# Fp16 node products for the later layers of a graph network, and its first layer's products interleaved with the building of the adjacency matrix

### What does this kernel compute?

```python
def _edge_conv(x, src, dst, W, b):          # three layers, each followed by relu
    xi, xj = x[dst], x[src]
    m = jnp.concatenate([xi, xj - xi], axis=-1) @ W + b
    s = jax.ops.segment_sum(m, dst, num_segments=N)
    cnt = jax.ops.segment_sum(jnp.ones(...), dst, num_segments=N)
    return s / jnp.maximum(cnt, 1.0)[:, None]
# graph part: concat([x, h1, h2, h3]) @ Wf + bf
# attention part: layernorm_gamma(softmax(q) @ (softmax(k)^T v) @ Wout, gamma)
x = x + graph(xn) + attention(xn)
x = x + scan(layernorm(x))
```

### Which lines change?

- In layers 1 and 2 the node and own products are made of fp16 parts. The activations leave ScalarE scaled by a power of two, as an fp16 value and, through VectorE (`h_rests`), an fp16 rest; `split_weights` does the same for the weights on VectorE. Each fp32 matmul becomes three fp16 matmuls of the same columns. The scale is taken back in the instructions that read the result.
- The tiles of layers 1 to 3 use four PSUM banks instead of two.
- The first layer's node products stay fp32, but are placed, with their ScalarE and VectorE parts, between the blocks of the `AT` building. The attention's last normalization moves from VectorE to GpSimd and ScalarE, and its addition to `X` becomes a third fp32 matmul of each of these tiles (identity times `att`, 256 columns).
- A layer's own products for its first chunk come before that chunk's aggregation, in all three layers.

```diff
+        def y_bank(l, t):
+            return ps[t % 2] if l == 0 else ps[(0, 1, 6, 7)[t % 4]]
+        def tiles_ahead(n):
+            return [t for t in range(NT) if n % SU == 0 and t * (NU // SU) // NT == n // SU]
...
@@ gpsimd @@
+            for t in range(NT):
+                pool.wait_ge(S["att_stats"], t + 1)
+                nc.gpsimd.tensor_scalar(att[:, t, :], att[:, t, :], stat[:, t, 0:1], None, ALU.subtract) \
+                    .then_inc(S["att_n"], 1)
+                pool.wait_ge(S["att_n"], 2 * t + 1)
+                nc.gpsimd.tensor_tensor(att[:, t, :], att[:, t, :], gam, ALU.mult).then_inc(S["att_n"], 1)
...
@@ scalar @@
+            scale_attention(0)
+            scale_attention(1)
+            for n in range(NU):
+                for t in tiles_ahead(n):
+                    first_part(0, t)
+                    if t + 2 < NT:
+                        scale_attention(t + 2)
+                act.wait_ge(S["counts_done"], n + 1)
...
-                        nc.scalar.activation(hT[:, k, c0:min(c0 + w, NP)], tmp[:, k, 0:min(w, NP - c0)],
-                                             ACT.Relu).then_inc(S["h_done"], 1)
+                        nc.scalar.activation(h16[:, k, c, 1, :], tmp[:, k, :], ACT.Relu,
+                                             scale=h_scale_f[:, l + 1, 0:1])
+                        nc.scalar.activation(tmp[:, k, :], tmp[:, k, :], ACT.Relu,
+                                             scale=h_scale_f[:, l + 1, 0:1]).then_inc(S["h_hi"], 1)
...
@@ vector @@
+            def split_weights(l):
+                dve.wait_ge(S["wf_loaded", l], 16)
+                for raw, parts in ((Wcat[:, l % 2], Wcat16[l % 2]), (Wd[:, l % 2], Wd16[l % 2])):
+                    n = raw.shape[2]
+                    vals = rounded[:, 0:KH * n].rearrange("p (k n) -> p k n", k=KH)
+                    step(nc.vector.tensor_copy(vals, raw))
+                    for k in range(KH):
+                        step(nc.vector.tensor_tensor(parts[:, k, 0, :], raw[:, k, :], vals[:, k, :], ALU.subtract))
+                    step(nc.vector.tensor_copy(parts[:, :, 1, :], vals))
+                nc.vector.nop().then_inc(S["w_split"], 1)
...
-            for t in range(NT + 1):
-                if t < NT:
-                    nc.vector.scalar_tensor_tensor(out=att[:, t, :], in0=att[:, t, :], scalar=stat[:, t, 0:1],
-                                                   in1=gam, op0=ALU.subtract, op1=ALU.mult) \
-                        .then_inc(S["att_n"], 1)
-                if t:
-                    dve.wait_ge(S["att_n"], t)
-                    nc.vector.scalar_tensor_tensor(out=X[:, t - 1, :], in0=att[:, t - 1, :],
-                                                   scalar=rstd[:, t - 1:t], in1=X[:, t - 1, :],
-                                                   op0=ALU.mult, op1=ALU.add).then_inc(S["att_added"], 1)
-                    second_part(0, t - 1)
+            def h_rests(l, c):
+                for k in range(KH):
+                    dve.wait_ge(S["h_hi"], (l * NC + c) * KH + k + 1)
+                    nc.vector.tensor_tensor(h16[:, k, c, 0, :], tmp[:, k, :], h16[:, k, c, 1, :], ALU.subtract) \
+                        .then_inc(S["h_done"], 1)
...
@@ -951,6 +1011,11 @@ (behind the two one-hot instructions of block n)
+                if n:
+                    for t in tiles_ahead((n - 1) * SU):
+                        second_part(0, t)
...
@@ tensor @@
+            def y_tile(l, t):
+                n = l * NT + t
+                if l and t * P % CW == 0:
+                    pe.wait_ge(S["h_done"], ((l - 1) * NC + t * P // CW + 1) * KH)
+                if l:
+                    pe.wait_ge(S["cat_added"], max(n - 3, NT))
+                elif t >= 2:
+                    pe.wait_ge(S["cat_added"], t - 1)
+                if l == 0:
+                    pe.wait_ge(S["att_scaled"], t + 1)
+                    for k in range(KH):
+                        nc.tensor.matmul(ps[t % 2][:, :], hT[:, k, col(t)], Wcat[:, 0, k, :],
+                                         start=(k == 0), stop=False, skip_group_check=True)
+                    ins = nc.tensor.matmul(ps[t % 2][:, D:2 * D], ident[:, :], att[:, t, :], start=False, stop=True,
+                                           skip_group_check=True)
+                elif l < LAYERS:
+                    c, j = divmod(t * P, CW)
+                    for k in range(KH):
+                        for h_part, w_part in ((1, 1), (1, 0), (0, 1)):
+                            ins = nc.tensor.matmul(y_bank(l, t)[:, :], h16[:, k, c, h_part, j:j + P],
+                                                   Wcat16[l % 2][:, k, w_part, :],
+                                                   start=(k == 0 and h_part == w_part),
+                                                   stop=(k == KH - 1 and h_part == 0))
...
             for n in range(NU):
+                for t in tiles_ahead(n):
+                    y_tile(0, t)
                 if n % SU == 0:
                     pe.wait_ge(S["hot_ready"], 2 * (n // SU + 1))
...
+            def own_products(l, c):
+                c0, w = CHUNKS[c]
+                m = l * len(CHUNKS) + c
+                if m:
+                    pe.wait_ge(S["t2_done"], m * KH)
+                else:
+                    pe.wait_ge(S["some_done"], NC)
+                for k in range(KH):
+                    for h in range(KH):
+                        if l == 0:
+                            ins = nc.tensor.matmul(ps[4 + k][:, 0:w], Wd[:, l % 2, h, col(k)],
+                                                   hT[:, h, c0:c0 + w], start=(h == 0), stop=(h == KH - 1))
+                            continue
+                        for w_part, h_part in ((1, 1), (1, 0), (0, 1)):
+                            ins = nc.tensor.matmul(ps[4 + k][:, 0:w], Wd16[l % 2][:, h, w_part, col(k)],
+                                                   h16[:, h, c, h_part, 0:w], ...)
...
+                pe.wait_ge(S["wd_done"], l + 1)
+                own_products(l, 0)
                 pe.wait_ge(S["y_lo"], (l + 1) * NT)
-                pe.wait_ge(S["wd_done"], l + 1)
                 for c, (c0, w) in enumerate(CHUNKS):
...
+                    if c:
+                        own_products(l, c)
```

More of the change, by code:

```diff
@@ L131, in graph_layer_kernel @@
         expo = sb("expo", [P, 1], I32)
+        h_scale = sb("h_scale", [P, LAYERS, 2], I32)
+        h_scale_f = h_scale[:, :, :].bitcast(F32)
+        y_scale = sb("y_scale", [P, LAYERS], F32)
         counted = sb("counted", [P, 2], F32)
@@ L144, in graph_layer_kernel @@
         wout = early(KH * D).rearrange("p (k n) -> p k n", k=KH)
-        gam = early(D)
+        gam = tmp[:, 1, 0:D]
         bfb = early(D)
@@ L163, in graph_layer_kernel @@
         xn = early(2 * D).rearrange("p (b n) -> p b n", b=2)
-        att = kraw
+        att = yp32[:, 0:NT * D].rearrange("p (t n) -> p t n", t=NT)
         cut2 = [0]
@@ L218, in weight_part @@
             return words[:, i * u_words:(i + 1) * u_words].bitcast(FP16).rearrange("p (k n) -> p k n", k=KH)
+        h16 = hT[:, :, :].rearrange("p k n -> p (k n)").bitcast(FP16) \
+            .rearrange("p (k c q n) -> p k c q n", k=KH, q=2, n=CW)
+        Wcat16 = [Wcat[:, b, :, :].rearrange("p k n -> p (k n)").bitcast(FP16)
+                  .rearrange("p (k q n) -> p k q n", k=KH, q=2) for b in range(2)]
+        Wd16 = [Wd[:, b, :, :].rearrange("p k n -> p (k n)").bitcast(FP16)
+                .rearrange("p (k q n) -> p k q n", k=KH, q=2) for b in range(2)]
+        rounded = squares[:, :].bitcast(FP16)
         Uhi = [weight_part(wc0, i) for i in range(3)]
@@ L266, in graph_layer_kernel @@
         wd_done y_done y_hi y_lo cat_added agg_done u_done t1_done t2_done t3_done h_done
-        mean2_done norm_ready norm_sum scale_ready
+        mean2_done norm_ready norm_sum scale_ready h_hi w_split
         std2_done rstd2_done x2_stat xn2_ready xt2_done xt2_copied
@@ L278, in graph_layer_kernel @@
                 S[n_, l_] = sem(f"{n_}{l_}")
-            for n_ in ("wcat_loaded", "wf_loaded", "wd_loaded"):
+            for n_ in ("w_loaded", "wf_loaded"):
                 S[n_, l_] = sem(f"{n_}{l_}")
@@ L380, in _ @@
                     sp.dma_start(Wcat[:, l % 2, :, 0:D], Ws[l][D:2 * D, :].rearrange("(k p) n -> p k n", p=P)) \
-                        .then_inc(S["wcat_loaded", l], 16)
+                        .then_inc(S["w_loaded", l], 16)
                 sp.dma_start(Wcat[:, l % 2, :, D:2 * D],
@@ L388, in _ @@
                     sp.dma_start(Wd[:, l % 2, :, :], Ws[l][0:D, :].rearrange("(k p) n -> p k n", p=P)) \
-                        .then_inc(S["wd_loaded", l], 16)
-            sp.wait_ge(S["norm_ready"], LAYERS)
+                        .then_inc(S["w_loaded", l], 16)
+            sp.wait_ge(S["w_split"], LAYERS - 1)
             for g, u in enumerate((U_i, U_c, U_o)):
@@ L557, in _, with first_part, scale_attention @@
```

(108 more changed lines are left out.)

5 lines of the change are left out of this document (4 added, 1 removed).

### What did one profiled run look like?

How to read it: one execution, slowest core, us unless ns; L and a number is a source line. 1 busy time by engine, 2 the same in 40 slices (tenths; PEclk the granted TensorE clock), 3 DMA queues, 4 the chain that set the end, 5 groups by cost and what they waited for, 6 DMA issues and landing times.

```text
span 1342.2 us, 38478 instructions
## 1 busy us (share of the span) xinstructions
PE 1147.3 (85%) x13655; PEld 771.3 (57%) x13655; DVE 822.4 (61%) x2667; ACT 419.9 (31%) x1687; POOL 25.5 (2%) x47
## 2 busy tenths in 40 slices
PE   4878886689999999999988888557988999799996
PEld 2446644554444444344455666446877888688884
DVE  5657789984433132412286777666777777777775
ACT  2214435730012001201035555443333333333331
POOL 1004000000000000000000000000000000000000
PEclk9988996569999999999988888655555555555555
DMA  7000000000000000000000000000000000000002
GB/s 203 1 1 0 1 0 17 1 1 0 1 8 9 0 8 1 0 0 9 8 24 1 0 0 0 1 1 1 0 1 3 0 0 0 2 2 0 0 0 78
DMA packets 14755, 12.97 MB, mean 10 GB/s; under 512 B 2168, under 2 KB 14428, under 8 KB 14684
## 3 DMA queue, kind: packets, MB, share of 16 engines
q1 hardware_dynamic: 14684, 11.99, 3.0%
HBM read 9.43 MB, written 2.56 MB: 9 GB/s over the span
## 4 chain that ended last, share of the span: by engine, by line
PE 48%; DVE 31%; ACT 13%; issue 7%; DVEq 1%; DMA 0%; ACTq 0%
PE bank L1387 19%; PE bank L1202 9%; DVE Yp L1114 8%; PE bank L1479 6%; DVE Yp L1124 6%; DVE rz L950 5%; ACT Yp L634 5%; ACT Yp L629 4%; PE bank L1407 4%; PE bank L1438 3%; ACT Yp L627 2%; PE bank L1456 1%; PE bank L1287 1%; DVE Yp L1129 1%; DVE AT L1083 1%
## 5 line engine op out<-in xcount | busy, mean ns | idle before, releaser
L1387 PE MATMUL bank<-AT,Yp 128*128 (+2 forms) x1200 | 258.2, 377 | 2.4 <-DVE Yp L910 2.4
L1479 PE MATMUL bank<-Yp,rz 128*128 128x32 f16 x3744 | 155.0, 187 | 92.4 <-DVE Yp L1129 50.2
L1456 PE MATMUL bank<-AT,ident_h 128*128 (+1 forms) x1878 | 203.2, 225 | 1.2 <-DVE AT L1083 1.2
L1479 PEld LDWEIGHTS bank<-Yp,rz 128*128 128x128 f16 x3744 | 123.6, 103 | 135.2 <-DVE Yp L1129 71.7
L1387 PEld LDWEIGHTS bank<-AT,Yp 128*128 (+1 forms) x1200 | 117.5, 98 | 144.4 <-issue 10.6
L1114 DVE TENSOR_TENSOR_SCAN Yp<-Yp 128x128 f32<-128x128 f32 x312 | 132.6, 425 | 93.9 <-ACT Yp L629 90.1
L1465 PE MATMUL bank<-Yp,rz 128*128 (+1 forms) x4800 | 175.7, 189 | 0.0
L1456 PEld LDWEIGHTS bank<-AT,ident_h 128*128 128x128 f16 x1878 | 150.7, 105 | 19.3 <-issue 1.4
L1465 PEld LDWEIGHTS bank<-Yp,rz 128*128 128x128 f16 x4800 | 156.7, 105 | 6.2
L627 ACT ACTIVATE Yp<-bank 128x64 f32<-128x64 f32 x312 | 70.7, 227 | 208.5 <-PE bank L1479 208.4
L1029 DVE SCALAR_TENSOR_TENSOR tmp<-bank,scale,rz 128x512 f32<-128x512 f32 (+1 forms) x30 | 20.9, 738 | 187.2 <-PE bank L1387 187.2
(11 more groups left out here) (201 smaller groups left out, 1195.1 us busy)
## 6 DMA issues: line engine op xcount, KB each, us to landing
out<-X SPq DMA_DIRECT2D x4, 512.0 KB
X<-in_x SPq DMA_DIRECT2D x3, 640.0 KB, 5.8
Wcat<-in_L_gnn_Wf SPq DMA_DIRECT2D x4, 256.0 KB, 4.1
AT<-in_L_mix_Wqkv SPq DMA_DIRECT2D x1, 768.0 KB, 8.6
Wcat<-in_L_gnn_W SPq DMA_DIRECT2D x3, 256.0 KB, 4.8
Wd<-in_L_gnn_W SPq DMA_DIRECT2D x3, 256.0 KB, 5.3
AT<-in_src SPq DMA_DIRECT2D x1, 640.0 KB
AT<-in_dst SPq DMA_DIRECT2D x1, 640.0 KB
```

The costliest lines, as they stand in the source:

```text
L1387: ins = nc.tensor.matmul(ps[base + k][:, 0:w], lhs, rhs, start=start and part == 0, stop=stop and part == 1)
L1456: nc.tensor.matmul(ps[2 * g + u % 2][:, 0:GW], ident_h[:, :], part, start=q == 0, stop=False, skip_group_check=True)
L1479: ins = nc.tensor.matmul(bank[:, o:o + CH], Vhi[:, k, col(b)], chunks(new_h[u % 2], 1, shift)[:, k], start=False, stop=k == KH - 1, skip_g ...
```

### How long did it take before?

| | before |
|---|---|
| time, median of 3 (lowest to highest) | 1344.66 us (1343.63 to 1344.82) |
| profiled execution, own time and span | 1343.88 us, 1342.2 us |
| mean granted clock of TensorE, share of full speed | 0.762 |
| busy share of the span: TensorE matmul, weight load | 85%, 57% |
| busy share: VectorE, ScalarE, GpSimd | 61%, 31%, 2% |
| chain that ended last, by engine | PE 48%, DVE 31%, ACT 13%, issue 7% |
| of it the aggregation (L1387), node products (L1202) | 19%, 9% |
| of it the one-hot rows (L950), own products (L1407) | 5%, 4% |

### What was predicted before the run?

TensorE was taken to pace layers 1 and 2, VectorE the merged layer-0 stage. The terms -17.6 - 8.4 - 10.6 + 6 = -30.6 us gave 1314 us, 8 in 10 between 1301 and 1334.

### What happened to the run time?

Run time went down by 2.6%.

| | before | after |
|---|---|---|
| time, median (lowest to highest) | 1344.14 us (1341.9 to 1344.82, 4 runs) | 1308.67 us (1305.74 to 1311.28, 4 runs) |
| profiled execution, own time and span | 1343.88 us, 1342.2 us | 1305.74 us, 1304.1 us |
| mean granted clock of TensorE | 0.762 | 0.778 |

The changed kernel takes 0.9738 of the time of before, 95% interval 0.9712 to 0.9765: 35.2 us less by the ratio. The forecast was 1314 us, with a range of 1301 to 1334 us, so the measured time lies inside the range. The runs after spread over 5.5 us and the profiled one is the fastest of them, so the spans differ by a little more, 38.1 us.

What follows compares the result with a forecast made beforehand.

Steps and rivals of the forecast that it cites:

- fp16 parts: Layers 1 and 2: three fp16 matmuls replace each fp32 one; -17.6 us over 40 node tiles, -8.4 us over ten chunks' own products.
- The own products ahead in layers 1 and 2: Hides TensorE's 1.2 us wait for the last tile's fp16 rest; first tiles wait about as long for split activations: zero together.
- The wait at the first tiles: Layers 1 and 2: first tiles wait for split activations about as long as the 1.2 us hidden.
- The merged stage: Layer 0's node stage (32.6 us) and one-hot stage (73.4 us) merge, VectorE pacing: -32.6 + 18 + 4 = -10.6 us.
- the 20 x 0.9 = 18 us for the tiles on VectorE: Merged stage of layer 0: the node tiles add 18 us to VectorE's 73.4 us of work.
- the 4 us for stalls: Merged stage of layer 0: allowance of 4 us for stalls between the engines.
- The own products ahead in layer 0: Placed ahead, they wait for the bounds, ending at 294.3, where the aggregation began at about 288.2: +6 us.
- The feared slow path: Merged stage: fp32 tiles at half clock give TensorE 134 us of work, +28 instead of -10.6, about 1353 us; thought unlikely.
- GpSimd's new work during the attention: During the attention, GpSimd's added work may slow VectorE by a few microseconds.

### Why the prediction came true, and where its terms were off

The forecast was 1314 us, 8 in 10 between 1301 and 1334; measured were 1308.67 us, 35 us below the kernel before. Two causes make the kernel faster. Products of layers 1 and 2 are made of fp16 parts: with those layers put back in fp32 the kernel loses 23.1 us. And the first layer's node tiles run on TensorE while VectorE writes the one-hot rows, with the attention's normalization taken off VectorE: the degree sums, the first work behind that stage, start 21.0 us earlier in the profile; with the tiles taken out from under the one-hot rows again the kernel loses 33.7 us, with the normalization back on VectorE 17.9 us. A third part, a layer's first own products put ahead of its aggregation, works against them and costs 10.9 us. The mechanisms of the forecast were right; that the sum came as close as 5 us is partly luck, because two of its terms were wrong by 10.4 and 3.9 us in opposite directions.

**fp16 parts, forecast -26 us in two layers: right.** Layers 1 and 2 are TensorE's: it is busy 33.6 of 35.7 us in the node stage of the kernel before. There four 512-column fp32 matmuls take 3.43 us, 0.86 us each, and one in fp16 takes 0.216 us, a ratio of 4.0, so three in place of one save a quarter. The two layers became 12.6 and 12.4 us shorter; undoing the fp16 parts alone gave 138.2 instead of 126.5 us for layer 1. By parts, in layer 1: the node products with the wait behind them went from 36.8 to 26.8 us, the own products of the five chunks from 16.9 to 12.75 us, and 1.6 us were lost at a new gap. The Trainium skill (FP8 and Floating Point Precision, TensorE Precision Notes) lists true fp32 as four passes through the array; by that rule, the trace agrees, with the ratio of 4.0.

**The own products ahead in layers 1 and 2, forecast zero (a wait of 1.2 us hidden, another as long brought in): about right in sum, with another counterweight.** With the own products put back behind the aggregation layer 1 took 126.1 instead of 126.5 us. The hidden wait for the last fp16 rest is 1.27 us. What eats it is a wait that the forecast didn't see: the second chunk's aggregation waits until VectorE has read the first chunk's, which used to happen behind the own products and now leaves 1.6 us open (296.67 to 298.28 in layer 0, likewise in the others). The wait at the first tiles, which the forecast had named as the counterweight, is 0.7 us, and at the same place of the kernel before TensorE waited 0.9 us, so it is no new cost. By the code the second chunk is written to other PSUM banks than the first, so that wait may be stricter than it has to be; no run loosened it.

**The merged stage, forecast -10.6 us: right in mechanism, too small by half.** The start of the degree sums moved from 285.93 to 264.89 us. The model was right: VectorE paces the stage. Putting the normalization back on VectorE cost 17.9 us, though it took matmuls off TensorE. Three terms of the sum were mis-sized. The first is the 20 x 0.9 = 18 us for the tiles on VectorE, taken from busy times; the timeline of the changed kernel (start us, us, instruction) shows that these durations overlap:

```profile
200.49 0.48 DVE L972 SCALAR_TENSOR_TENSOR Yp<-bank,y_scale,Yp 128x256 f16<-128x256 f32 x1
200.88 0.42 DVE L984 TENSOR_TENSOR X<-X,bank 128x256 f32<-128x256 f32 x1
201.21 0.91 DVE L1010 TENSOR_TENSOR rz<-iota_u,pair_u 128x1440 f16<-128x1440 f16 x1
```

From the first to the one-hot row is 0.72 us, and the whole stage, from the first one-hot row at 174.8 to 263.3 us, holds 15.1 us beside the 73.4 of one-hot rows: 2.9 us less than forecast. The second is the 4 us for stalls, which weren't needed: VectorE is busy 87.3 of 87.8 us. The third is the start: VectorE begins the one-hot rows at 174.8 us, not at 178.0 where the forecast let the stage begin. Of these 3.2 us, 1.9 are the normalization that stood there (from 176.1 us in the kernel before) and is no longer VectorE's; the other 1.3 us are an earlier end of the attention. Together the three are 10.1 of the 10.4 us. The 1.3 us are not safely an effect of the change: in the four profiled runs that keep this stage as it is the one-hot rows begin between 173.4 and 176.8 us, and the degree sums 90.0 to 90.1 us later each time.

**The own products ahead in layer 0, forecast +6 us: right cause, too small.** Between the degree sums and the end of layer 0 the changed kernel loses 9.9 us. 6.2 us are an idle wait for VectorE's bounds, because two of the five degree sums lie in the PSUM banks that the own products write. The other terms were missed: behind that idle stretch, which shows a granted clock of 0.50, the own products took 5.97 us instead of 3.43 (+2.5 us), and the gap behind the first chunk is +1.6 us; the first aggregation no longer starts at the lower clock, -0.7 us. With the degree sums in other banks and the order kept, the own products took 3.70 us and the stretch 105.5 us (the kernel 1299.64 us); with the order of before the stretch took 104.8 us (the kernel 1296.5 us). The code waits for the bounds of all five chunks, where two free the banks; the second of these ends at about 269.8 us and the own products start at 273.4, so waiting for two alone might have won back some 3.6 us. That is an estimate from the timeline; no run tried it.

**The feared slow path (+28 us with the fp32 tiles at the half clock): didn't come.** The granted clock in the merged stage was 0.98, full speed or 2.4 GHz nearly throughout, where it had been 0.53 with count matmuls alone, near 1.2 GHz. With the tiles taken out of the stage again it fell back to 0.53. The Trainium skill (TensorE: Matmul & The Clock Gate, What's actually happening) says that throttled is the default and activity releases it; the trace agrees, since the same count matmuls ran at either clock by what stood between them.

**GpSimd's new work during the attention, feared at a few microseconds: about half a microsecond, as the two engines mostly took turns.** GpSimd was busy 32.2 us between 124 and 175.5 us, and VectorE's instruction there with both inputs in SBUF kept its 408 ns. That is no proof that the engines don't disturb each other: by the timeline not one of its 20 executions overlaps with an instruction of GpSimd, which waits for VectorE's statistics of the tile (one runs from 167.32 to 167.73 us, GpSimd works up to 167.09 and again from 167.92 us). Where the two do meet, VectorE is slower. The second one-hot instruction of the changed kernel, at 175.7 us, runs beside GpSimd's last multiplication and takes 1.87 us; in the run with the normalization on VectorE no such instruction takes more than 1.36 us. And in the kernel before, VectorE's 20 subtractions of 128x256 fp32 from 98.5 us on (L844) take 403 ns at the least and 943 ns in the median, while GpSimd adds rows of the same shape (L455) from 99.1 to 116.1 us:

```profile
L844 DVE TENSOR_TENSOR AT<-AT x20: 403/943/947, 98.5 to 114.6; 128x256 f32<-128x256 f32 x19, 68x256 f32<-68x256 f32 x1
L455 POOL TENSOR_TENSOR X<-X,AT x20: 714/904/910, 99.1 to 115.2; 128x256 f32<-128x256 f32 x20
L1010 DVE TENSOR_TENSOR rz<-iota_a,pair_a x35: 1347/1356/1873, 175.7 to 261.5; 128x2304 f16<-128x2304 f16 x35
```

The Trainium skill (Perfetto Trace Analysis, Optimizing Scalar/DVE Operations) warns that the two share an SBUF port, so that moving work from VectorE to GpSimd might not help. These rows agree with the warning, and the move paid all the same, because almost none of GpSimd's new work fell beside such an instruction.

The errors of the two layer-0 terms, -10.4 and +3.9 us, partly cancel, and with about +1 us from layers 1 and 2 (24.9 us gained where 26 were forecast) that brings the time from 1314 to near 1309. Either error alone would have left the forecast inside its range, at about 1304 or 1318 us. Another -2.1 us stands in the last stretch of the profiled run, where nothing was changed but the banks; in the run with the own products behind the aggregation this stretch is 1297.4 - 624.04 = 673.4 us, as before, so it is taken for variation between runs.

**The two halves of the merged stage need each other.** With the interleaving but the normalization on VectorE the degree sums started at 284.39 us, with the normalization moved but the tiles in one run at 299.07, before the change at 285.93, with both at 264.89. Alone, the first gains 1.5 us, which is within the variation of the stage's start. The second alone loses 13 us: TensorE paces the tiles there and gets one more matmul for each, 20 x 0.43 = 8.6 us, and the tiles start later, since they now wait for the normalization, where the kernel before had 2 of the 20 done at 178.1 us.

### What carries over to other kernels?

When two stages are paced by different engines, putting one under the other is worth at most the shorter one (here 32.6 us), less the work that it brings to the pacing engine (here 15.1 us, counted by distances between starts and not by durations); so look first for work that can be moved off that engine. What is moved to GpSimd may slow VectorE where both read SBUF at the same time, so look at what will stand beside it. Before work is put ahead of a stage to fill a wait, look at what its output banks still hold: a product that needs no input of VectorE can still wait for VectorE to empty its bank, and here the stretch behind the wait ran at the lower clock as well. Waits that stood behind other work (here, one chunk's aggregation on the reading of the chunk before) come to light when that work moves.

### What did the runs show of the hardware?

The same 630 count matmuls of 80 columns ran at a granted clock of 0.53 when TensorE had 46.6 us of work in 73.4 us, and at 0.98 when fp32 tiles stood between them (71.7 of 87.8 us); without the identity matmul, in a stage stretched by VectorE, the window from 176 to 283 us shows 0.90:

```profile
176.00:283.00 107.00, 71.84 (x708) 41.87 (x709) 105.57 (x152) 59.84 (x125) 0.00 (x0) 0.90 0.02 6
```

The forecast had feared a mixture between the two levels. A stretch of 6.2 us without TensorE work was enough for the half clock: in the run with the normalization back on VectorE the 20 matmuls of the degree sums ahead of it took 1.29 us, at the full clock, and the four fp32 own products behind it 6.11 us, where they take 3.43 us at the full clock. In the changed kernel itself the clock had fallen before that stretch already, since its degree sums took 2.30 us; so there the 2.5 us lost by the own products can't be put down to the 6.2 us alone. VectorE's instructions with both inputs in SBUF were slower in the two places where GpSimd worked beside them: 0.94 us against 0.40 us at 128x256 fp32, 1.87 us against 1.36 us at 128x2304 fp16. GpSimd's own instructions took 923 and 729 ns for 256 columns, by the profile's durations.
